# A fused adaLN block on eight cores: modulation loaded first with its shift summed on VectorE, and four tiles of the second branch moved beside the last heads

## The chip, the cores and the metric

The kernel runs on one Trainium2 chip, on all 8 cores, in one launch. Each core takes one of the eight batch elements, so the cores share nothing but the chip. The metric is device time of the slowest core in microseconds (us), as a median over runs.

## What is computed

For one core x is 2048 tokens by 1024 features, and c is one vector of 1024.

```python
mod = (silu(c) @ wmod).reshape(6, 1024)      # sa, ca, ga, sb, cb, gb
h  = layernorm(x) * (1 + ca) + sa
x  = x + gate(ga) * attention(layernorm(h) * gamma + beta)  # 16 heads of 64, softmax, Wo
h  = layernorm(x) * (1 + cb) + sb
x  = x + gate(gb) * (quantised(h) @ ternary_weight.T * scale + bias)
```

`gate` keeps the sign and lifts the size to at least 0.25. `quantised` rounds each token to 8 bits by its own largest absolute value: so a token's whole row must be known before its first quantised value. The ternary weight is packed four to an integer and is unpacked on the chip.

## The kernel before

It is written with an instruction stream for each engine and semaphores between them. Nothing plans the order: on each engine the instructions run as the code lists them, and `wait_ge` holds the whole engine. Tokens are worked in 16 tiles of 128.

**Start.** SyncE's queue issues x tiles 0 to 7 and then 16 tiles of `wmod` (eight for the scale ca, eight for the shift sa). TensorE multiplies the `wmod` tiles by silu(c) in fp32 (L764), ScalarE copies the two results out as `ca1` (L379) and `sa` (L381). GpSimd's queue issues the first query and key weights (`load_qk`), x tiles 8 to 15, and the value weights `wv` and `wv2`. For each pair g of tiles VectorE takes statistics (`stats`, L497), applies the scale (`scale`, L505) and the shift with a running sum (L530), ScalarE squares (`jka`, L388) and writes the twice-normalised tile in bf16 (`yr`, L412), SyncE issues a DMA transpose into `x2T` (L225), and for four tiles together VectorE applies gamma and beta (`gain`, L513). Statistics and scale of the first four pairs run before the loop of ten steps, and a table `AHEAD` says which pairs get their shift in which step. TensorE makes keys and queries of the first head pair (L787) and values (L776) from each block of four tiles; ScalarE takes the values out (`vt`, L371).

**Attention.** There are 8 head pairs and 64 half-units h, each of 8 steps (8 pairs of score matmuls, 8 exponentials of 128x1024, 16 matmuls with the values). Head pair p has h = 8p to 8p+7: four blocks of 512 queries, two heads each. The loop on TensorE over m takes two steps at a time, four m (b = 0 to 3) to one h. It waits for exponential 2m and issues the scores 2m+2 and 2m+3 (`qk`, L828, L829), then matmuls of values (`pv`, L838). Projections of the next head pair (`fill`) lie between, in PSUM bank 7; from h = 58 on there are none. VectorE takes each h out (`head_out`, L584, L585), makes reciprocals (`recip`, L591) and normalises (`normalise`, L596). It also sums the later four parts of the modulation (`mod_sum`, L607), unpacks the ternary weight, and in h = 59 to 62 multiplies Wo by its gate into `wop` (L705), two row blocks to an h.

**Second branch.** After the last head a loop over k runs through the 16 tiles. TensorE makes the output projection of tile k (L956) and the feed-forward matmul of tile k-4 (L972), 16 matmuls each. VectorE adds x (`x1`, L718, which it reads from PSUM), ScalarE squares (L455), VectorE makes the variance, ScalarE the root by logarithm and exponential (L458, L460), VectorE makes `hr` in two instructions (L748, L751) and its largest absolute value (L754), then for the tile before the quantising scales (L739 to L742). ScalarE quantises in two instructions (L468, L471), SyncE issues a transpose into `qT`, GpSimd adds the gated bias (L347), and VectorE adds the feed-forward result (L725), which SyncE stores.

On VectorE a tile of the second branch waits twice for ScalarE, for its square (`s_q2`) and for its root (`s_r3`):

```python
v.scalar_tensor_tensor(x1[:, k % 7, :], bank2(2 * (k % 2)), 1.0, xr[:, k % 4, :],
                       ALU.mult, ALU.add, accum_out=sh[:, k:k + 1]
                       ).then_inc(s_x1, 1)
...
v.wait_ge(s_q2, k + 1)
...
v.wait_ge(s_r3, k + 1)
```

Of the kernel before, what the change touches and what calls it, by code (L numbers as in the profile page):

```python
# [12 lines left out]
D = 1024  # L13
# [3 lines left out]
NP = 8  # L17
# [7 lines left out]
def build_nc():  # L25
# [22 lines left out]
    wos = sb("wos", [128, 4, D], F32, 16)  # L48
    xr = sb("xr", [128, 4, D], F32, 16)
# [7 lines left out]
    zr = sb("zr", [128, 2, D], F32, 88)  # L57
    qT = sb("qT", [128, 4, FC, 128], BF16, 96)
    wv = sb("wv", [128, FC, 512], BF16, 112)
    wst2 = sb("wst2", [128, 2, D], F32, 112)  # L60
    hr = sb("hr", [128, 3, D], F32, 112)
# [6 lines left out]
    x1 = sb("x1", [128, 7, D], F32, 128)  # L68
    macc0 = sb("macc0", [128, D], F32, 156)
    pr = sb("pr", [128, 7, 1024], BF16, 160)  # L70
    scb = sb("scb", [128, FC, 128], F32, 160)
# [6 lines left out]
    yr = sb("yr", [128, 3, D], BF16, 176)  # L78
# [7 lines left out]
    jkb = sb("jkb", [128, 2, D], BF16, 182)  # L86
# [30 lines left out]
    sh = small("sh", [128, NT], F32)  # L117
    ssq = small("ssq", [128, NT], F32)
# [33 lines left out]
    d_t = [sem(f"d_t{i}") for i in range(3)]  # L152
# [7 lines left out]
    d_xr = [sem(f"d_xr{i}") for i in range(4)]  # L160
# [4 lines left out]
    s_scb, s_ca, s_sa = sem("scb"), sem("ca"), sem("sa")  # L165
    s_v1, s_r1, s_t, s_h = sem("v1"), sem("r1"), sem("t"), sem("h")
    s_hq, s_v2, s_r2, s_n2, s_y = sem("hq"), sem("v2"), sem("r2"), sem("n2"), sem("y")
    s_x2, s_kqp, s_kqe = sem("x2"), sem("kqp"), sem("kqe")
# [11 lines left out]

    s_wop, s_x1, s_q2, s_v3, s_r3 = sem("wop"), sem("x1"), sem("q2"), sem("v3"), sem("r3")
# [24 lines left out]

    AHEAD = {0: (0,), 1: (1,), 2: (2,), 3: (3,), 4: (4, 5), 5: (6,), 6: (7,)}

    with nc.Block() as blk:

        @blk.sync
        def _(sy):
            sy.dma_start(cT[:, :], c_h.rearrange("o (k p) -> p (o k)", p=128),
                         allow_slow_non_contiguous=True).then_inc(d_c, 16)
            for i in range(8):
                sy.dma_start(xt[i][:, :], x_h[i * 128:(i + 1) * 128, :]).then_inc(d_x[i], 16)
            for n in range(16):
                if n >= 12:
                    sy.wait_ge(s_acc, n - 11)
                c = slice(D, 2 * D) if n < 8 else slice(0, D)  # L220
                sy.dma_start(wst[n % 12][:, :], wm_h[n % 8 * 128:(n % 8 + 1) * 128, c]  # L221
                             ).then_inc(d_w[n % 12], 16)
            for i in range(NT):
                sy.wait_ge(s_y, i + 1)
                sy.dma_start_transpose(x2T[:, :, i * 128:(i + 1) * 128], yr[:, i % 3, :]  # L225
                                       ).then_inc(d_t[i % 3], 16)
# [32 lines left out]
            for i in range(4):  # L259
                sy.wait_ge(s_wo, 5 + i)  # L260
                sy.dma_start(xr[:, i, :], x_h[i * 128:(i + 1) * 128, :]).then_inc(d_xr[i], 16)

            for k in range(NT + 5):
                if k + 4 < NT:
                    sy.wait_ge(s_x1, k + 1)
                    sy.dma_start(xr[:, k % 4, :], x_h[(k + 4) * 128:(k + 5) * 128, :]
                                 ).then_inc(d_xr[k % 4], 16)
                if k >= 5:
                    i = k - 5
                    sy.wait_ge(s_out, i + 1)  # L270
                    sy.dma_start(out_h[i * 128:(i + 1) * 128, :], x1[:, i % 7, :]
                                 ).then_inc(d_st[i % 7], 16)
                if 1 <= k <= NT:
                    i = k - 1
                    sy.wait_ge(s_q, i + 1)
                    if i >= 4:
                        sy.wait_ge(s_ffp, i - 3)
                    sy.dma_start_transpose(qT[:, i % 4, :, :], q8[:, i % 2, :]
# [5 lines left out]
        def _(g):  # L284
# [14 lines left out]
            g.wait_ge(s_acc, 10)  # L299
            load_qk(0)  # L300
            for i in range(8, NT):
                if i == 12:
                    g.wait_ge(s_acc, 16)
# [5 lines left out]
            g.wait_ge(s_y, 6)  # L309
# [28 lines left out]
            g.wait_ge(s_fe, 58)  # L338
            for kc in range(8):
                if kc >= 4:  # L340
                    g.wait_ge(s_wo, kc - 3)
                g.dma_start(wos[:, kc % 4, :], wo_h[kc * 128:(kc + 1) * 128, :]
                            ).then_inc(d_wo[kc % 4], 16)

            for k in range(NT):
# [664 lines left out]
```

## Time and profile before

| | |
|---|---|
| median of 3 runs | 873.17 us (871.01 to 873.23) |
| profiled execution, its own time | 872.75 us |
| its span on the slowest core (core 2) | 871.0 us |
| spans of the eight cores | 865.8 to 871.0 us |
| busy: TensorE, VectorE, ScalarE, GpSimd | 745.6, 598.1, 672.7, 92.5 us |
| granted TensorE clock, mean | 0.964 |

The span runs from the first to the last instruction of the slowest core; the time of the execution is 1.75 us more. Busy shares are averages over stages with different limits, so the stages have to be read one by one. Every time of day below is in microseconds from the start of the span.

### The profile page before, as it was taken

The page shows a single profiled execution, that of the slowest core. Times are in us where ns is not written, and L with a number is a line of the kernel's source. Part 1 is how long each engine was busy: PE and PEld are TensorE (multiplying, and loading weights), DVE is VectorE, ACT ScalarE, POOL GpSimd, SP SyncE. Part 2 cuts the span into 40 slices and gives each one's busy share as a digit, 9 for nine tenths or more (in the row PEclk, how much of TensorE's full clock was granted, in tenths as well). Part 3 has the DMA queues.
Part 4 walks back from the last instruction along what each step waited for, and adds up shares of the span by engine and source line. Part 5 has one row for each costly group of instructions (what it writes and reads, how often), then busy time and mean ns, then how long its engine had stood idle before and what let it go on. Part 6 is the DMA issues. An engine that isn't in the chain of part 4 may idle for free.

```text
span 871.0 us, 12421 instructions; the slowest of 8 cores (865.8 to 871.0 us)
## 1 busy us (share of the span) xinstructions
PE 745.6 (86%) x3552; PEld 263.4 (30%) x3552; DVE 598.1 (69%) x914; ACT 672.7 (77%) x820; POOL 92.5 (11%) x94
## 2 busy tenths in 40 slices
PE   0850898999999999999998999999999778879877
PEld 0320333333333322323323322322222223334332
DVE  6167754366565667776787878878776566788885
ACT  1014784999999999999998999999999992455542
POOL 2030100000010001001010001001000001332331
PEclk9995899999999999999999999999999988989999
DMA  7999353200040005224243125224213231345534
GB/s 207 317 247 170 49 83 63 37 7 13 14 84 8 13 16 103 64 87 87 83 134 55 55 69 116 56 52 89 81 38 110 77 117 49 92 150 170 156 86 169
DMA packets 85249, 79.98 MB, mean 92 GB/s; under 512 B 63296, under 2 KB 71488, under 8 KB 85184
## 3 DMA queue, kind: packets, MB, share of 16 engines
q1 hardware_dynamic: 59024, 46.16, 19.5%
q0 software_dynamic: 26160, 33.04, 16.7%
q8 instruction: 30, 0.49, 0.2%
q14 instruction: 35, 0.29, 0.1%
HBM read 60.31 MB, written 8.39 MB: 79 GB/s over the span
## 4 chain that ended last, share of the span: by engine, by line
PE 61%; DVE 13%; ACT 8%; DMA 7%; issue 6%; SPq 2%; DVEq 1%; ACTq 1%; POOL 0%; POOLq 0%
PE PS L838 24%; PE PS L828 15%; PE PS L858 11%; ACT pr L440 4%; DMA wst<-wmod 3%; DMA x2T<-yr 3%; PE PS L868 3%; DVE x L718 2%; DVE hr L751 2%; DVE hr L748 2%; ACT jkb L455 2%; PE PS L972 2%; PE PS L879 2%; PE PS L776 2%; SPq L221 1%
## 5 line engine op out<-in xcount | busy, mean ns | idle before, releaser
L440 ACT ACTIVATE pr<-PS,negB 128x1024 bf16<-128x1024 f32 x512 | 528.1, 1122 | 18.2 <-PE PS L829 16.6
L838 PE MATMUL PS<-pr,vt 128*128 128x512 bf16 x1024 | 256.6, 384 | 0.3 <-DVE nq L639 0.2
L838 PEld LDWEIGHTS PS<-pr,vt 128*128 128x128 bf16 x1024 | 87.3, 98 | 153.7 <-issue 78.8
L858 PE MATMUL PS<-x2T,wqk 128*128 128x512 bf16 x464 | 128.8, 380 | 0.6 <-DVE vt L627 0.6
L591 DVE RECIPROCAL rt<-rt 128x256 f32<-128x256 f32 x64 | 111.6, 1745 | 0.3
L584 DVE COPY ot<-PS 64x512 f32<-64x512 f32 x64 | 44.1, 689 | 97.6 <-PE PS L838 96.8
L828 PE MATMUL PS<-q_st,k_st 64*128 64x512 bf16 x256 | 77.2, 381 | 14.6 <-ACT pr L440 13.5
L828 PE MATMUL PS<-q_sw,k_sw 64*128 64x512 bf16 x256 | 76.8, 380 | 7.5 <-ACT pr L440 7.5
L829 PE MATMUL PS<-q_sw,k_sw 64*128 64x512 bf16 x256 | 77.7, 383 | 0.0
L829 PE MATMUL PS<-q_st,k_st 64*128 64x512 bf16 x256 | 77.1, 381 | 0.0
L972 PE MATMUL PS<-wtf,qT 128*128 128x512 bf16 x256 | 61.8, 399 | 16.9 <-DVE x L725 16.9
L956 PE MATMUL PS<-wop,attn 128*128 128x512 bf16 x256 | 60.9, 394 | 7.4 <-DVE x L718 7.2
L455 ACT ACTIVATE jkb<-x 128x1024 bf16<-128x1024 f32 x16 | 16.9, 1057 | 57.6 <-DVE x L718 57.6
L858 PEld LDWEIGHTS PS<-x2T,wqk 128*128 128x128 bf16 x464 | 40.2, 97 | 59.8 <-issue 25.5
L317 POOL DMA_DIRECT2D wst<-wmod x32 | 19.2, 600 | 363.4 <-DVE macc L607 205.8
L764 PE MATMUL PS<-wst,scb 128*128 128x512 f32 x64 | 30.0, 623 | 27.2 <-DMA wst<-wmod 27.2
L347 POOL TENSOR_TENSOR x<-x,gbias 128x1024 f32<-128x1024 f32 x16 | 37.7, 2354 | 123.3 <-DVE hr L751 123.3
L787 PE MATMUL PS<-x2T,wqk 128*128 128x512 bf16 x48 | 14.9, 477 | 39.3 <-DVE x2T L513 39.3
L585 DVE COPY rt<-PS 64x512 f32<-64x512 f32 x64 | 44.1, 689 | 0.9
L776 PE MATMUL PS<-wv,x2T 128*128 128x512 bf16 x192 | 42.9, 379 | 0.0
L972 PEld LDWEIGHTS PS<-wtf,qT 128*128 128x128 bf16 x256 | 25.3, 101 | 52.7 <-issue 27.3
L956 PEld LDWEIGHTS PS<-wop,attn 128*128 128x128 bf16 x256 | 25.6, 101 | 40.9 <-issue 13.5
(118 smaller groups left out, 767.8 us busy)
## 6 DMA issues: line engine op xcount, KB each, us to landing
wst<-wmod POOLq DMA_DIRECT2D x32, 512.0 KB, 4.1
wst<-wmod SPq DMA_DIRECT2D x16, 512.0 KB, 21.7
xr<-x SPq DMA_DIRECT2D x16, 512.0 KB, 3.4
out<-x SPq DMA_DIRECT2D x16, 512.0 KB, 3.4
xt<-x SPq DMA_DIRECT2D x8, 512.0 KB, 13.0
xt<-x POOLq DMA_DIRECT2D x8, 512.0 KB, 8.9
q_sw<-q_st SPq DMA_DIRECT2D x64, 64.0 KB, 2.0
wos<-wo POOLq DMA_DIRECT2D x8, 512.0 KB, 4.9
```

The costliest lines, as they stand in the source:

```text
L347: g.tensor_tensor(x1[:, k % 7, :], x1[:, k % 7, :], gbias[:, :], ALU.add).then_inc(s_xg, 1)
L440: a.activation(pr[:, s % 7, :], bank2(2 * (s % 3)), AF.Exp, bias=negB[:, 4 * (p % 2) + qb:4 * (p % 2) + qb + 1], scale=0.125).then_inc(s_e ...
L584: v.tensor_copy(ot[val, o, :], PS[val, 6, :])
L585: v.tensor_copy(rt[val, o, :], PS[den, 6, :]).then_inc(s_o, 1)
L591: v.reciprocal(rt[:, n % 2, c], rt[:, n % 2, c])
L776: ins = t.matmul(PS[:, bank, :], x2T[:, k, i * 128:(i + 1) * 128], wvh[:, k, :], start=(k == 0), stop=(k == FC - 1))
L828: t.matmul(PS[:, b, :], ke, qe, start=True, stop=True)
L829: t.matmul(PS[:, b + 1, :], ko, qo, start=True, stop=True, tile_position=(64, 0)).then_inc(s_qk, 1)
L838: ins = t.matmul(PS[:, 6, :], vt[:, j + 8 * h, p % 4, m], pr[:, s % 7, c], start=(j == 0 and h == 0), stop=(j == 7 and h == 1))
L858: ins = t.matmul(PS[:, 7, :], wqk[:, up % 2, w, k, :], x2T[:, k, ub * 512:(ub + 1) * 512], start=(k == 0), stop=(k == 7))
L956: ins = t.matmul(PS[:, 2 * (k % 2) + c, :], attn[:, d, k * 128:(k + 1) * 128], wop[:, d, c * 512:(c + 1) * 512], start=(d == 0), stop=(d = ...
L972: ins = t.matmul(PS[:, 4 + 2 * (i % 2) + c, :], qT[:, i % 4, f, :], wtf[:, f, c * 512:(c + 1) * 512], start=(f == 0), stop=(f == FC - 1))
```

## The change

It has two parts, and a new layout of the on-chip memory that gives each tile of several arrays its own place.

**Start.** The `wmod` tiles are issued ahead of x tiles 0 to 7. TensorE multiplies only the eight of the scale; VectorE multiplies and adds those of the shift into `acc`, and TensorE sums `acc` over the partitions with one pair of fp32 matmuls. On GpSimd's queue x 8 to 15 wait for x 3, `wv` for the second transposable tile and `wv2` for the sixth. All pairs now go through one loop: statistics and scale of a pair stand in the step in which its shift stands. `gain` is split: VectorE takes four of eight chunks, ScalarE (`gain_act`) the other four. `yr` has seven buffers for three.

**Second branch.** Wo is multiplied by its gate in h = 58 and 59, four row blocks each. In h = 60 to 63 TensorE makes the output projection of tile h-60 in two halves through bank 7 (`out_half`), and VectorE adds x to each. In h = 61 to 63 and behind the last head the variance, root, `hr` and scales of tiles 0 to 3 follow. GpSimd quantises these four tiles. The loop behind the last head starts at tile 4. `xr` has two buffers for four, `zr` one for two.

```diff
-            for i in range(8):
-                sy.dma_start(xt[i][:, :], x_h[i * 128:(i + 1) * 128, :]).then_inc(d_x[i], 16)
             for n in range(16):
...
+            for i in range(8):
+                sy.dma_start(xt[i][:, :], x_h[i * 128:(i + 1) * 128, :]).then_inc(d_x[i], 16)
...
-            g.wait_ge(s_acc, 10)
+            g.wait_ge(s_acc, 8)
             load_qk(0)
+            g.wait_ge(d_x[3], 16)
             for i in range(8, NT):
...
+            g.wait_ge(s_y, 2)
             g.dma_start(wv[:, :, :], wv_h[:, 0:512].rearrange("(k r) c -> r k c", r=128)
                         ).then_inc(d_v[0], 16)
+            g.wait_ge(s_y, 6)
             g.dma_start(wv2[:, :, :], wv_h[:, 512:1024].rearrange("(k r) c -> r k c", r=128)
                         ).then_inc(d_v[1], 16)
...
             for k in range(NT):
+                if k < 4:
+                    g.wait_ge(s_as, k + 1)
+                    if k >= 1:
+                        g.wait_ge(s_qp, k)
+                    g.tensor_scalar(zr[:, :], hr[k % 3][:, :], asc[:, k:k + 1], MAGIC,
+                                    ALU.mult, ALU.add).then_inc(s_zp, 1)
...
+                    g.tensor_scalar(q8[:, k % 2, :], zr[:, :], MAGIC, None, ALU.subtract
+                                    ).then_inc(s_qp, 1)
...
+                if s >= 8 * 61 and s % 8 == 1:
+                    square2(s // 8 - 61)
+                if s >= 8 * 61 and s % 8 == 4:
+                    root2(s // 8 - 61)
...
+            for k in range(8):
+                n = 8 + k
+                v.wait_ge(d_w[n % 12], 16 * (n // 12 + 1))
...
+                    v.scalar_tensor_tensor(acc[:, :], wst[n % 12][:, :], sc[:, k:k + 1], acc[:, :],
+                                           ALU.mult, ALU.add).then_inc(s_sm, 1)
...
+            for it in range(11):
                 if it < 8:
+                    stats(it, 0)
+                    stats(it, 1)
+                if it in (3, 5, 7):
+                    b = (it - 3) // 2
+                    gain(slice(512 * b, 512 * b + 512))
...
+                if h >= 61:
+                    variance(h - 61, True)
                 if h >= 2:
...
+                if h >= 61:
+                    second_norm(h - 61)
+                    scales(h - 61)
...
+                if h >= 60:
+                    k = h - 60
+                    v.wait_ge(d_xr[k % 2], 16 * (k // 2 + 1))
+                    for c in range(2):
+                        cs = slice(512 * c, 512 * c + 512)
+                        v.wait_ge(s_woh, 2 * k + c + 1)
+                        v.scalar_tensor_tensor(x1[k][:, cs], PS[:, 7, :], 1.0, xr[k % 2][:, cs],
+                                               ALU.mult, ALU.add,
+                                               accum_out=(sh, shx)[c][:, k:k + 1]
+                                               ).then_inc((s_xh, s_x1)[c], 1)
             head_out(63)
+            variance(3, True)
             recip(31, 0)
             recip(31, 1)
             normalise(31)
...
+            second_norm(3)
+            scales(3)
...
+            def out_half(h, c, ds):
...
+                for d in ds:
+                    if d == 0:
+                        if k == 0 and c == 0:
+                            t.wait_ge(s_wo, 8)
+                            t.wait_ge(s_at, 29)
+                        t.wait_ge((s_x1, s_xh)[c], k + c)
+                    ins = t.matmul(PS[:, 7, :], attn[:, d, k * 128:(k + 1) * 128],
+                                   wop[:, d, c * 512:(c + 1) * 512],
+                                   start=(d == 0), stop=(d == NP - 1))
+                if ds[-1] == 7:
+                    ins.then_inc(s_woh, 1)
...
                         pv(8 * h - 2)
                         pv(8 * h - 1)
                     fill(h, range(0, 3))
+                    out_half(h, 0, range(0, 3))
                 elif b == 1:
                     fill(h, range(3, 5))
                     norm(h - 1)
                     fill(h, range(5, 8))
+                    out_half(h, 0, range(3, 8))
                 elif b == 2:
...
                     for s in range(8 * h, 8 * h + 3):
                         pv(s)
+                    out_half(h, 1, range(0, 4))
                     values(h, range(0, 4))
                 else:
...
                     for s in range(8 * h + 3, 8 * h + 6):
                         pv(s)
+                    out_half(h, 1, range(4, 8))
...
-            for k in range(NT + 4):
+            for k in range(4, NT + 4):
```

`variance`, `second_norm` and `scales` are the old instructions of the second branch (L729 to L755) under names; `variance` adds the sums of the two halves first.

## Rows read from the trace of the kernel before

**Rows 1.** Stages: busy us of each engine, granted clock, DMA share, GB/s.

```profile
151.80:686.40 534.60, 511.95 (x2612) 167.93 (x2610) 375.80 (x510) 512.88 (x573) 34.51 (x53) 1.00 0.26 60
...
727.30:847.60 120.30, 98.81 (x422) 41.66 (x420) 98.42 (x176) 57.89 (x88) 35.24 (x15) 0.94 0.43 127
```

**Rows 2.** Chain of waits, start: start us, us, what.

```profile
19.35 25.40 DMA wst<-wmod
...
67.92 13.49 DMA x2T<-yr
```

**Rows 3.** Timeline of ScalarE, start: the shift, and the first exponentials.

```profile
57.24 1.02 ACT L381 ACTIVATE sa<-PS 128x1024 f32<-128x1024 f32 x1 [15.76 <-PE PS L764]
...
151.83 3.12 ACT L440 ACTIVATE pr<-PS,negB 128x1024 bf16<-128x1024 f32 x3
```

**Rows 4.** Groups of instructions by line and shape, 0 to 140 us.

```profile
L497 DVE BATCH_NORM_STATS2 bst<-xt 128x6 f32<-128x512 f32 x32 | 20.1, 683 | 2.8 <-DMA xt<-x 2.4 <-issue 0.4
...
L505 DVE SCALAR_TENSOR_TENSOR xt<-xt,mv,ca 128x1024 f32<-128x1024 f32 x16 | 19.6, 1280 | 17.7 <-ACT ca L379 17.4 <-issue 0.3
L412 ACT ACTIVATE yr<-xt,nm,r 128x1024 bf16<-128x1024 f32 x16 | 19.1, 1234 | 13.0 <-DVE nm L547 7.3 <-DMA x2T<-yr 5.7
...
L371 ACT ACTIVATE vt<-PS 128x512 bf16<-128x512 f32 x19 | 9.8, 585 | 0.7 <-PE PS L776 0.7
```

**Rows 5.** Timeline of TensorE, start.

```profile
31.44 8.82 PE L764 MATMUL PS<-wst,scb 128*128 128x512 f32 x20 [0.43 <-DMA wst<-wmod]
...
143.58 3.40 PE L787 MATMUL PS<-x2T,wqk 128*128 128x512 bf16 x8 [3.17 <-DVE x2T L513]
```

**Rows 6.** The transposes of L225.

```profile
DMA to landing us min/median/max: 3.0/3.2/13.5
```

**Rows 7.** Timeline of TensorE, last heads and second branch.

```profile
686.42 0.39 PE L828 MATMUL PS<-q_st,k_st 64*128 64x512 bf16 x1
...
690.36 0.37 PE L828 MATMUL PS<-q_st,k_st 64*128 64x512 bf16 x1 [1.40 <-ACT pr L440]
...
690.90 1.47 PE L838 MATMUL PS<-pr,vt 128*128 128x512 bf16 x6
...
736.50 5.30 PE L956 MATMUL PS<-wop,attn 128*128 128x512 bf16 x16 [4.17 <-DVE x L718]
...
760.37 3.61 PE L956 MATMUL PS<-wop,attn 128*128 128x512 bf16 x16 [0.58 <-DVE x L718]
```

**Rows 8.** One stretch of the second branch, columns as in the first group.

```profile
735.00:740.00 5.00, 3.50 (x10) 1.32 (x11) 3.14 (x10) 2.78 (x5) 1.38 (x1) 0.72 0.32 105
```

**Rows 9.** Timeline of ScalarE, last heads: 25 exponentials without a gap.

```profile
683.08 25.22 ACT L440 ACTIVATE pr<-PS,negB 128x1024 bf16<-128x1024 f32 x25
```

**Rows 10.** Timeline of VectorE, end of the heads, and small scales.

```profile
721.79 0.69 DVE L584 COPY ot<-PS 64x512 f32<-64x512 f32 x1 [4.35 <-PE PS L838]
...
723.29 3.36 DVE L591 RECIPROCAL rt<-rt 128x256 f32<-128x256 f32 x2
...
770.18 0.16 DVE L741 RECIPROCAL asc<-arc 128x1 f32<-128x1 f32 x1
```

**Rows 11.** Chain of waits, second branch.

```profile
727.33 1.24 DVE x L718 x2
728.65 1.16 ACT jkb L455 x2
...
730.52 0.29 ACT lv L458
...
731.20 1.30 DVE hr L748
...
735.13 1.23 DVE x L718 x2
...
759.00 1.24 DVE x L718 x2
```

**Rows 12.** The bias add on GpSimd, page of the profile.

```profile
L347 POOL TENSOR_TENSOR x<-x,gbias 128x1024 f32<-128x1024 f32 x16 | 37.7, 2354 | 123.3 <-DVE hr L751 123.3
```

More of the change, by code:

```diff
@@ L47, in build_nc @@
     wop = sb("wop", [128, FC, D], BF16, 0)
-    wos = sb("wos", [128, 4, D], F32, 16)
-    xr = sb("xr", [128, 4, D], F32, 16)
+    wos = [sb(f"wos{i}", [128, D], F32, (80, 84, 112, 116)[i]) for i in range(4)]
+    xr = [sb(f"xr{i}", [128, D], F32, (120, 156)[i]) for i in range(2)]
     attn = sb("attn", [128, NP, S], BF16, 32)
@@ L67, in build_nc @@
     k_sw = sb("k_sw", [128, 2, 1024], BF16, 152)
-    x1 = sb("x1", [128, 7, D], F32, 128)
+    x1 = [sb(f"x1_{i}", [128, D], F32, (16, 20, 24, 28, 128, 136, 144)[i]) for i in range(7)]
     macc0 = sb("macc0", [128, D], F32, 156)
     pr = sb("pr", [128, 7, 1024], BF16, 160)
+    acc = sb("acc", [128, D], F32, 164)
     scb = sb("scb", [128, FC, 128], F32, 160)
@@ L77, in build_nc @@
     sa = sb("sa", [128, D], F32, 172)
-    yr = sb("yr", [128, 3, D], BF16, 176)
+    yr = [sb(f"yr{i}", [128, D], BF16, (176, 178, 180, 140, 142, 156, 158)[i]) for i in range(7)]
     macc1 = sb("macc1", [128, D], F32, 182)
@@ L117, in build_nc @@
     sh = small("sh", [128, NT], F32)
+    shx = small("shx", [128, 4], F32)
     ssq = small("ssq", [128, NT], F32)
@@ L151, in build_nc @@
     d_x = [sem(f"d_x{i}") for i in range(NT)]
-    d_t = [sem(f"d_t{i}") for i in range(3)]
+    d_t = [sem(f"d_t{i}") for i in range(7)]
     d_qk = [sem(f"d_qk{i}") for i in range(2)]
@@ L159, in build_nc @@
     d_wo = [sem(f"d_wo{i}") for i in range(4)]
-    d_xr = [sem(f"d_xr{i}") for i in range(4)]
+    d_xr = [sem(f"d_xr{i}") for i in range(2)]
     d_qt = [sem(f"d_qt{i}") for i in range(4)]
@@ L506, in scale, with gain @@
                                            ALU.subtract, ALU.mult).then_inc(s_t, 1)
-            def gain(b, c, last):
+            def gain(c):
                 for i in range(c.start // 128, c.stop // 128):
-                    v.wait_ge(d_t[i % 3], 16 * (i // 3 + 1))
-                for k in range(FC):
+                    v.wait_ge(d_t[i % 7], 16 * (i // 7 + 1))
+                for k in range(4):
                     ins = v.tensor_scalar(x2T[:, k, c], x2T[:, k, c], gcol[:, k:k + 1],
                                           bcol[:, k:k + 1], ALU.mult, ALU.add)
-                if last:
-                    ins.then_inc(s_x2, 1)
@@ L518, in _ @@
[L518 to L537 removed]
+                ins.then_inc(s_x2, 1)
@@ L538, in _ @@
+            v.wait_ge(d_gb, 32)
+            for it in range(11):
+                if it < 8:
+                    stats(it, 0)
+                    stats(it, 1)
+                if it in (3, 5, 7):
+                    b = (it - 3) // 2
+                    gain(slice(512 * b, 512 * b + 512))
+                if 1 <= it < 9:
+                    g = it - 1
+                    c = slice(2 * g, 2 * g + 2)
+                    v.wait_ge(s_hq, 2 * g + 2)
                     v.scalar_tensor_tensor(mm2[:, c], sh[:, c], 1.0 / D / D, sh[:, c],
@@ L781, in _ @@
                 t.wait_ge(s_x2, b + 1)
+                t.wait_ge(s_xa, b + 1)
                 c = slice(b * 512, (b + 1) * 512)
```

364 lines of the change are left out of this document (198 added, 166 removed).

## The prediction

> **What bounds the kernel now.** I read the stages first, then the chain of waits at both ends, then the timelines of the engines on it. Three regimes appear. From the first exponential at 151.83 [rows 3] to half-unit 60 at 686.42 [rows 7] TensorE is busy 512 of 535 us and ScalarE 513 [rows 1]: neither part of the change touches this stretch but for the Wo products, so I carry its 534.6 us over unchanged. Behind the heads, 727.33 to 847.6, no engine is full: VectorE 98 of 120 us, TensorE 99, ScalarE 58 [rows 1]. There the chain goes round between VectorE and ScalarE: x1, square, variance, root, two `hr`, maximum, next x1. The first x1 starts at 727.33, the fifth at 759.00 [rows 11], so a tile costs 7.9 us, and TensorE's 32 matmuls (2 x 3.61 less overlap [rows 7], about 7.0) hide behind it. The start is a chain of loads: `wmod` until 44.75, then a transpose of 13.49 us [rows 2], with the shift only at 57.24 + 1.02 [rows 3].
>
> **The start, step by step.** Before, x and all `wmod` land by about 46 and TensorE still has seven `wmod` tiles to multiply, at 8.82 / 5 = 1.76 us each [rows 5]: 44.9 + 12.3 = 57.2, which is where `sa` starts.
> - Shift. 24 tiles in about 46 us are 1.9 us each, so the sixteenth could land at 31; if loads finish in bunches (one took 25.40 [rows 2]) it is as late as 46. The query and key weights now move in the middle of the stream. I take 40. Then one VectorE product, 1.28 by a neighbour of the same form [rows 4], one fp32 pair, 1.76 or twice that after idling, and the copy, 1.02 [rows 3]: `sa` at 46 instead of 58.
> - What this costs. Statistics and scale of four pairs ran before under the loads; now all eight pairs do everything in one row on VectorE: 4 x 0.683 + 2 x 1.28 + 2 x 1.28 [rows 4] and small ones, 8.0 us a pair. x 1 lands at about 44.5, pair 0 is shifted at 51, pair 2 at 67, and the statistics of pair 3 end at 69.7.
> - `gain` 0 waits for four transposes. They are issued to 66.5, under the loads of x 8 to 15 and `wv`; a transpose takes 3.2 us alone and 13.5 under such a load [rows 6]. `wv2` is now held back, so I take 72 as landing, a wait of 2.3 us. Queued behind this wait are the variance and scale of the next pairs, and ScalarE's half of `gain` waits likewise. First projections at 74. VectorE's half of a gain is two thirds of a microsecond per pair. Pair 3's squares end at 81.
> - From then ScalarE sets the pace. A step with values, root, `yr`, squares and either `gain` or key copies is 4 x 0.585 + 1.0 + 2 x 1.23 + 2 x 1.16 + 2.0 [rows 4, 11] = 10.1 us. A `gain` chunk on ScalarE is not in the trace: between 0.25 (half the 0.585 of a PSUM copy of that size [rows 4]) and 0.585; I take 0.5, as the form is the same size. Working through steps 4 to 7, the first without values, gives 8 + 10.5 + 10 + 11 (it waits for transposes): 120.5. The last `yr` is at 126.5, its transpose 3.5 later, `gain` 2 us: 132. The last key projection starts there instead of at 143.58 [rows 5], and the first exponential came 8.25 us behind it [rows 3, 5]: 140.2. **Gain 11.6 us**, bounds 4 (`wmod` at 46 and a full 13.5 for the transposes) and 19 (31 and no wait).
>
> **Wo products.** Four at 1.2 us in h = 58 and 59 on VectorE, which idles more than 2 us an h there; the last ends at 688.6 in the old time of day, where TensorE wants it at 687.9. 0.7 us on the path.
>
> **Heads 60 to 63 (old time of day).** TensorE per half-unit: four score pairs at 0.54 (690.36 to 690.90), 16 value matmuls at 0.235 (1.47 for six) [rows 7], and now 16 projections at 0.216 (3.61 / 16, less the pipelined end): 9.4 us against 8 before, when exponentials at 25.22 / 25 = 1.01 us [rows 9] set the pace. h = 60 starts at 686.42, with 0.9 us of waits its second half is out of TensorE at 696.7, and x1 of tile 0 is done at 697.5.
>
> From h = 61 a loop closes. TensorE's second half of tile k needs bank 7, which VectorE frees only with the first half of x1, and this stands behind `second_norm` and `scales` of tile k-1 in VectorE's order. These wait for ScalarE's root, which stands behind three exponentials behind the square, which waits for x1 of tile k-1, whose second half TensorE makes last in the h before. Round once: TensorE's 4 + 4 projections, a score group and six value matmuls 3.7; half of x1 0.8; square 1.2; three exponentials 3.0; root 0.65 (730.52 to 731.20 [rows 11]); `second_norm` 3.95 (731.20 to 735.13 [rows 11]); scales 0.5 (three of 0.16 [rows 10]); half of x1 0.8: **14.6 us per half-unit** against 8.0. The halves of x1 aren't in the trace: I take 0.69 of a copy of 512 [rows 10] and its read; the bound above is a full 1.24 [rows 11], 0.5 more each. Reciprocal and normalise lie beside the exponentials and cost nothing here. TensorE idles some 4 us in each of the three. Where it idled 4.17 us before, 16 matmuls then took 5.30 instead of 3.61 [rows 7], with a mean granted clock of 0.72 [rows 8], the lower level of 1.2 GHz for part of it. That is 1.7 us more in a link of the loop. What waits behind: `head_out` is not late, but scores are, so ScalarE's exponentials starve too.
>
> x1 of tile 3: 697.5 + 3 x (14.6 + 1.7) = 746.4. Then, in VectorE's order, `head_out` 1.4 and variance 0.9, two reciprocals and normalise 4.04 (723.29 to 727.33 [rows 10, 11]), `second_norm` 3.95, scales 0.5, x1 of tile 4 1.24 and 0.3 of waits: 12.4. x1 of tile 4 ends at 758.8; before it ended at 759.00 + 1.24 = 760.2 [rows 11]. **Gain 1.4 us**, where four tiles at 7.9 us, 31.6, were taken out. Bounds: 22.4 if the loop stays open and the heads run at 9.4 (3 x 6.9 more), and a loss of 3 with 1.24 for each half of x1.
>
> **The rest of the second branch** keeps its order and its 110.8 us. GpSimd's two extra instructions a tile have no price in the trace; bounds are ScalarE's 1.24 form and its own 2.354 [rows 12], so three take at most 7.1 us of 16 and hide. Four `xr` buffers to two: the load is issued a tile and more ahead, hidden.
>
> Speaking against that: after tile 3's scales GpSimd still has three instructions when tile 4's `hr` begins on VectorE. In the rows GpSimd starts only behind the second `hr` [rows 11, 12], so no row shows the two together. The Trainium skill, SBUF — State Buffer, "Who interferes with whom", says that a VectorE instruction with two SBUF inputs and a GpSimd one that reads SBUF exclude each other. By it one instruction would wait for the remainder of another.
>
> **Sum** against the profiled execution: span 871.0 - 11.6 - 1.4 = 858.0, and 1.75 outside the span: 859.8. Its time of 872.75 stands 0.4 below the median of 873.17, so 860 as a median.
>
> **Rivals.**
> - *The loop stays open* (the first half of x1 finds bank 7 free in time, ScalarE's root comes early): heads at 9.4 us, 21 us better, 839. Against it: the order in the code is fixed and each link has a row. 0.08.
> - *The loads are kinder*: `sa` and x 1 at 37, transposes never waited for; 7 us better, 853. For it: fewer loads beside the transposes. 0.14.
> - *TensorE's clock costs more*: at 1.2 GHz through all of the 3.7 us link and into the first projections of tile 4, 2 us more each h; 866. 0.11.
> - *The engines' exclusion* just named, priced by GpSimd's row: one wait of 2.354 on the path [rows 12], 862. 0.04.
> - *Slower*: the transposes. If those of each of the first two blocks take the 13.5 us [rows 6] instead of about 5, because `wv2` and x 8 to 15 run beside them, `gain` 0 ends 8 us later and `gain` 1 another 8: with the head stretch as forecast 876. It decides from a combined delay of 13 us on. Against it: with loads finished the median is 3.2. 0.06.
> - *Likeliest*, as summed: 860, own range 854 to 866. 0.57.
>
> Two runs of this kernel that differ by under 0.3%, 2.6 us, can't be told apart. Faster has all but the last rival and the edge of the clock's, 0.92; within 0.3% 0.03; slower 0.05. The range must leave out no more than 2 in 10: 844 to 868 cuts off the open loop's 0.08 and the transposes' 0.06, and holds both bounds of the start (852.4 and 867.6) and the clock's rival.
>
> **What the new profile would show.** Right: `sa` at about 46; first transposed block multiplied at 74; first exponential near 140; in h = 61, 62 and 63 a wait of 4 us of TensorE's L-line of `out_half` on VectorE's x1, and half-units of 15 to 16 us; gaps between exponentials; x1 of tile 4 some 13 us earlier than before; 7.9 us a tile from there. Wrong: half-units below 11 us, a first exponential before 133 or after 148, or tiles of over 8.2 us.
>
> **What would make it wrong** above all is one link of the loop: if `x1`'s first half need not wait for the root, the head term is worth 21 us more.

## The result, and the profile after

| | before | after |
|---|---|---|
| median of the runs | 873.06 us (871.01 to 873.23) | 883.24 us (881.45 to 884.76) |
| span, slowest core | 871.0 us (core 2) | 882.9 us (core 7) |
| granted TensorE clock, mean | 0.964 | 0.940 |

The change makes the kernel slower: the ratio is 1.0116, 95% interval 1.0086 to 1.0147. The forecast was 860. Some executions fall into a slower state: the medians in us, here and below, are over all executions, and the ratios leave the slow ones out. On the slowest cores the 11.9 us divide into 8.7 up to the first exponential (151.83 [rows 3] to 160.57), 1.7 from there to x1 of tile 4 (759.00 [rows 11] to 769.41) and 1.5 behind it. As a mean of the eight cores the first exponential comes 6.4 us later (149.5 to 155.9).

**Start.** ScalarE's timeline (start us, us, engine, line, ...; in brackets the idle time before and what ended it), against [rows 3]:

```profile
44.01 1.02 ACT L402 ACTIVATE sa<-PS 128x1024 f32<-128x1024 f32 x1 [17.05 <-PE PS L857]
...
81.04 2.93 ACT L395 ACTIVATE x2T<-x2T,bcol,gcol 128x512 bf16<-128x512 bf16 x4 [12.73 <-DMA x2T<-yr]
...
160.57 3.12 ACT L482 ACTIVATE pr<-PS,negB 128x1024 bf16<-128x1024 f32 x3
```

The gains of the four blocks on VectorE:

```profile
81.05 1.38 DVE L557 TENSOR_SCALAR x2T<-x2T,gcol,bcol 128x512 bf16<-128x512 bf16 x4 [13.41 <-DMA x2T<-yr]
103.75 1.38 DVE L557 TENSOR_SCALAR x2T<-x2T,gcol,bcol 128x512 bf16<-128x512 bf16 x4 [5.42 <-DMA x2T<-yr]
129.24 1.38 DVE L557 TENSOR_SCALAR x2T<-x2T,gcol,bcol 128x512 bf16<-128x512 bf16 x4 [6.38 <-DMA x2T<-yr]
147.69 1.38 DVE L557 TENSOR_SCALAR x2T<-x2T,gcol,bcol 128x512 bf16<-128x512 bf16 x4 [6.03 <-DMA x2T<-yr]
```

TensorE's first projection before, in the line that [rows 5] leave out, and then TensorE after:

```profile
90.56 6.03 PE L787 MATMUL PS<-x2T,wqk 128*128 128x512 bf16 x16 [33.42 <-DVE x2T L513]
```

```profile
84.11 5.68 PE L880 MATMUL PS<-x2T,wqk 128*128 128x512 bf16 x16 [40.20 <-ACT x2T L395]
...
102.05 8.71 PE L868 MATMUL PS<-wv,x2T 128*128 128x512 bf16 x32 [4.92 <-DMA wv<-wv]
...
151.17 3.57 PE L880 MATMUL PS<-x2T,wqk 128*128 128x512 bf16 x8 [3.54 <-ACT x2T L395]
```

The transposes, against [rows 6], and two windows of the same core (length, busy us of TensorE, its weight loads, VectorE, ScalarE, GpSimd, granted clock, DMA share, GB/s):

```profile
DMA to landing us min/median/max: 3.1/5.5/19.4
```

```profile
60.00:70.00 10.00, 0.00 (x0) 0.00 (x0) 7.57 (x13) 5.66 (x12) 0.00 (x0) 0.50 1.37 127
70.00:80.00 10.00, 0.00 (x0) 0.00 (x0) 0.00 (x0) 0.00 (x0) 0.00 (x0) 0.50 1.37 130
...
716.00:721.00 5.00, 3.77 (x11) 1.01 (x12) 0.99 (x5) 1.21 (x2) 4.40 (x3) 0.54 0.00 0
```

The shift is there at 44.01 (forecast 46, before 57.24). Then the transposes of tiles 0 to 3 lie beside the load of `wv`: from 70 to 80 no compute engine does anything, the DMA engines are fully taken and move only 130 GB/s. The first gain's wait of 13.41 us is 8.3 to 14.3 on the eight cores. Three more gains wait 5.4 to 6.4 us each; the last of these waits, 6.03, isn't due to the value loads, as run 9 below has it too (6.06) with an eighth of them. TensorE waits 4.92 for `wv2`. From the first projection to the first exponential go 76.5 us, before 61.3 (90.56 to 151.83).

**Last heads.** TensorE, against [rows 7] (score matmuls L921 that open h = 61, 62 and 63, and the output projection L988), then ScalarE and VectorE:

```profile
705.61 0.39 PE L921 MATMUL PS<-q_sw,k_sw 64*128 64x512 bf16 x1
...
717.23 1.87 PE L988 MATMUL PS<-wop,attn 128*128 128x512 bf16 x4 [4.33 <-DVE x L812]
...
723.83 0.39 PE L921 MATMUL PS<-q_st,k_st 64*128 64x512 bf16 x1
...
734.94 1.86 PE L988 MATMUL PS<-wop,attn 128*128 128x512 bf16 x4 [3.82 <-DVE x L812]
...
741.22 0.39 PE L921 MATMUL PS<-q_sw,k_sw 64*128 64x512 bf16 x1
```

```profile
719.79 2.12 ACT L482 ACTIVATE pr<-PS,negB 128x1024 bf16<-128x1024 f32 x2 [5.53 <-PE PS L922]
724.81 1.06 ACT L463 ACTIVATE jkb<-x 128x1024 bf16<-128x1024 f32 x1 [2.90 <-DVE x L812]
```

```profile
711.75 1.28 DVE L692 SCALAR_TENSOR_TENSOR hr<-x,m,cb 128x1024 f32<-128x1024 f32 x1
...
716.38 0.69 DVE L812 SCALAR_TENSOR_TENSOR x<-PS,xr 128x512 f32<-128x512 f32 x1
...
769.41 1.22 DVE L829 SCALAR_TENSOR_TENSOR x<-PS,xr 128x1024 f32<-128x1024 f32 x1
...
774.80 3.17 DVE L695 SCALAR_TENSOR_TENSOR hr<-hr,r,sbr 128x1024 f32<-128x1024 f32 x1
...
779.21 1.21 DVE L829 SCALAR_TENSOR_TENSOR x<-PS,xr 128x1024 f32<-128x1024 f32 x1
```

The loop closes as written: `hr`, maximum and scales, 711.75 to 716.38, then half of x1, then TensorE. The half-units are 18.2 and 17.4 us long. And GpSimd, beside the slow `hr`:

```profile
769.60 1.12 POOL L353 TENSOR_SCALAR zr<-hr,asc 128x1024 f32<-128x1024 f32 x1 [11.08 <-DVE asc L708]
770.93 2.77 POOL L358 TENSOR_SCALAR q<-zr 128x1024 bf16<-128x1024 f32 x1 [0.22 <-POOL zr L353]
773.67 3.22 POOL L361 TENSOR_TENSOR x<-x,gbias 128x1024 f32<-128x1024 f32 x1
```

### The profile page after: what moved, and what is told of

It reads as the page before. It is cut to its first block, busy times and chain, and to the rows that moved or that the text cites. A ratio compares the mean times of both kernels' runs of the same rounds, so it can differ in the third digit from the quotient of the medians.

```text
span 882.9 us, 12424 instructions; the slowest of 8 cores (874.6 to 882.9 us)
## 1 busy us (share of the span) xinstructions
PE 743.2 (84%) x3524; PEld 259.3 (29%) x3524; DVE 604.2 (68%) x910; ACT 673.1 (76%) x828; POOL 108.8 (12%) x102
## 3 DMA queue, kind: packets, MB, share of 16 engines
q0 software_dynamic: 26160, 33.04, 17.4%
## 4 chain that ended last, share of the span: by engine, by line
PE 62%; DVE 14%; ACT 7%; issue 6%; DMA 6%; SPq 2%; DVEq 2%; ACTq 1%; POOLq 0%
PE PS L931 24%; PE PS L921 14%; PE PS L951 11%; PE PS L868 3%; ACT pr L482 3%; DVE hr L695 3%; PE PS L961 2%; DMA xt<-x 2%; DVE hr L692 2%; DMA x2T<-yr 2%; SPq L225 2%; PE PS L972 2%; DVE x L829 2%; ACT jkb L463 2%; DMA wv<-wv 2%
## 5 line engine op out<-in xcount | busy, mean ns | idle before, releaser
L921 PE MATMUL PS<-q_st,k_st 64*128 64x512 bf16 x256 | 77.2, 381 | 12.4 <-ACT pr L482 11.3
L921 PE MATMUL PS<-q_sw,k_sw 64*128 64x512 bf16 x256 | 77.7, 384 | 5.8 <-ACT pr L482 5.6
L463 ACT ACTIVATE jkb<-x 128x1024 bf16<-128x1024 f32 x16 | 16.9, 1057 | 62.1 <-DVE x L829 46.7
L868 PE MATMUL PS<-wv,x2T 128*128 128x512 bf16 x192 | 47.3, 406 | 9.2 <-DMA wv<-wv 4.9
L1068 PE MATMUL PS<-wop,attn 128*128 128x512 bf16 x192 | 43.4, 379 | 0.0
L732 DVE TENSOR_REDUCE nq<-PS 128x1 f32<-128x512 f32 x30 | 20.8, 692 | 22.0 <-PE PS L961 22.0
L659 DVE SCALAR_TENSOR_TENSOR macc<-wst,sc,macc 128x1024 f32<-128x1024 f32 x28 | 34.7, 1239 | 0.0
## 6 DMA issues: line engine op xcount, KB each, us to landing
xt<-x SPq DMA_DIRECT2D x8, 512.0 KB, 22.1
```

Source lines behind the costliest of these rows:

```text
L868: ins = t.matmul(PS[:, bank, :], x2T[:, k, i * 128:(i + 1) * 128], wvh[:, k, :], start=(k == 0), stop=(k == FC - 1))
L921: t.matmul(PS[:, b, :], ke, qe, start=True, stop=True)
L1068: ins = t.matmul(PS[:, 2 * (k % 2) + c, :], attn[:, d, k * 128:(k + 1) * 128], wop[:, d, c * 512:(c + 1) * 512], start=(d == 0), stop=(d = ...
```

## The experiments

All stand in one table, in the order of the text below. Ratios are to the kernel before, run beside each (its median was 871.1 to 875.5). The last four columns are times of day as means of the eight cores of the profiled execution: the starts of the first projection, the first exponential, the last exponential and the last x1. The same old start gave a first exponential of 149.5, 152.8, 152.3 and 147.8 in four kernels, so differences under 5 us in that column mean little by themselves.

| kernel | us | ratio, 95% | proj. | exp. | last exp. | last x1 |
|---|---|---|---|---|---|---|
| before | 873.06 | | 89.1 | 149.5 | 715.6 | 844.1 |
| after | 883.24 | 1.0116 | 83.4 | 155.9 | 743.8 | 853.4 |
| 1 new start alone | 877.77 | 1.0030 (1.0017 to 1.0042) | 83.9 | 154.2 | 719.4 | 846.8 |
| 2 branch alone | 878.45 | 1.0038 (1.0024 to 1.0052) | 91.7 | 152.8 | 739.6 | 849.5 |
| 3 `wv` behind the transposes | 878.88 | 1.0036 (1.0003 to 1.0069) | 74.1 | 146.4 | 733.0 | 842.5 |
| 4 half of x1 first | 863.99 | 0.9877 (0.9840 to 0.9914) | 82.4 | 151.8 | 726.5 | 832.1 |
| 5 as 4, old start | 862.26 | 0.9834 (0.9801 to 0.9866) | 90.8 | 152.3 | 727.0 | 832.9 |
| 6 as 4, all loads held | 863.38 | 0.9856 (0.9831 to 0.9882) | 75.3 | 152.7 | 727.3 | 832.9 |
| 7 as 4, `wv` before x 8 to 15 | 862.49 | 0.9843 (0.9816 to 0.9869) | 81.3 | 150.3 | 724.9 | 830.5 |
| 8 as 4, gains on VectorE | 867.57 | 0.9913 (0.9885 to 0.9942) | 80.8 | 155.6 | 731.1 | 836.3 |
| 9 as 4, small value loads | 854.49 | 0.9794 (0.9762 to 0.9825) | 74.8 | 142.6 | 717.0 | 822.6 |
| 10 as 5, small value loads | 852.12 | 0.9766 (0.9744 to 0.9788) | 82.5 | 142.7 | 717.3 | 823.2 |
| 11 as 5, tile 3 on ScalarE | 861.99 | 0.9861 (0.9771 to 0.9952) | 87.9 | 147.8 | 722.3 | 826.0 |
| 12 new start, staggered | 854.75 | 0.9804 (0.9776 to 0.9833) | 73.6 | 146.2 | 720.9 | 824.6 |
| 13 as 9, gains later | 859.03 | 0.9842 (0.9816 to 0.9868) | 80.6 | 150.1 | 724.8 | 830.4 |
| 14 as 12, gains later | 857.34 | 0.9833 (0.9807 to 0.9860) | 80.2 | 149.7 | 724.5 | 828.2 |
| 15 after, gains later | 892.88 | 1.0214 (1.0178 to 1.0251) | 89.3 | 159.6 | 748.0 | 857.6 |
| 16 as 11, `wv2` held | 851.29 | 0.9775 (0.9740 to 0.9811) | 83.2 | 143.3 | 718.1 | 821.8 |

**1 and 2. Each part alone.** Run 1 is the kernel before with the new start (its loads, statistics loop, gains and `yr` buffers); run 2 the changed kernel with the old one.

> The kernel before with the new start alone (modulation first, shift on VectorE, gain shared with ScalarE, weights held back); the second branch is the old one. Theory: the whole loss sits in the start: first exponentials 5 to 9 us later than before, 878 to 882, and the second branch is as before. Rival: the start lost only because of its slowest core; then within 2 us of before, 871 to 875.

> The changed kernel with the old start; only the second branch of four tiles beside the last heads is new. Theory: the loop of half-units 61 to 63 costs 17 to 18 us each and gives back all of the 31.6 us taken out, and the exclusion of VectorE and GpSimd costs 1.9 once: 873 to 877. Rival: moving the four tiles gains something and the start alone loses it: 860 to 868.

Either part alone is 0.3 to 0.4% slower. So the start isn't the whole loss, as I had expected of run 1, and run 2 lies above its 873 to 877. The new start reaches its first projection 5 us earlier and the first exponential 5 later; the branch takes 696.7 us from first exponential to last x1, against 694.6.

**3. Where the transposes' wait comes from.**

```diff
-            g.wait_ge(s_y, 2)
+            g.wait_ge(d_t[3], 16)
             g.dma_start(wv[:, :, :], ...
```

> The changed kernel, the first value weights issued only when the transposes of tiles 0 to 3 have landed. Theory (transposes and the casting weight loads share the DMA engines' time): these transposes land near 70 instead of 81, first projections start at 73 to 76 instead of 84, and the first values then wait for the weights until about 80 to 85; total 3 us less to 3 us more than the changed kernel. Rival (four transposes in a row are slow by themselves, or the tail of x holds them): landing stays at 78 or later.

With `wv` out of their way the first projection comes at 74.1, where the prediction had it, 9.3 us earlier than with the change. VectorE's first gain, core 4:

```profile
73.88 1.75 DVE L557 TENSOR_SCALAR x2T<-x2T,gcol,bcol 128x512 bf16<-128x512 bf16 x4 [1.33 <-DMA x2T<-yr]
```

The load, not the transposes themselves, made the wait. The kernel's time falls by 4.4 us only, though the last x1 comes 10.9 us earlier in the mean: the slowest core sets the time, and here the spans lie far apart, from 859.5 to 874.9 us.

**4. The order inside the loop of the heads.** In VectorE's order:

```diff
+                if h >= 60:
+                    add_half(h - 60, 0)
                 if h >= 61:
                     second_norm(h - 61)
                     scales(h - 61)
...
                 if h >= 60:
-                    k = h - 60
...
-                    for c in range(2):
...
+                    add_half(h - 60, 1)
```

> The changed kernel, but on VectorE the first half of x1 of tile k stands ahead of hr and scales of tile k-1, not behind them. Theory (the loop through bank 7 and the root): TensorE's 4 us waits in half-units 61 to 63 go, its clock stays up, half-units take 10 to 12 us instead of 17 to 18: 15 to 21 us less than the changed kernel, 862 to 868. Rival (the head stretch is bound by the work of TensorE or VectorE itself): under 5 us less.

First exponential to last x1 falls from 697.5 to 680.3 us. TensorE's first matmuls of a half-unit's projection, run 4, core 3, then the one wait that is left:

```profile
701.02 0.81 PE L992 MATMUL PS<-wop,attn 128*128 128x512 bf16 x3
...
711.91 0.81 PE L992 MATMUL PS<-wop,attn 128*128 128x512 bf16 x3
...
723.12 0.81 PE L992 MATMUL PS<-wop,attn 128*128 128x512 bf16 x3
...
729.86 1.02 PE L992 MATMUL PS<-wop,attn 128*128 128x512 bf16 x4 [0.81 <-DVE x L716]
```

Half-units of 10.9 and 11.2 us for 18.2 and 17.4. The loop is shown, and it was worth 17 us.

**5. The old start under that.**

> This is the change with its second branch and x1's first half ahead of the statistics, under the START of the kernel before (x loaded ahead of the modulation, TensorE sums the shift, value weights unheld). If the new start's loss is what the earlier runs say (first exponential 155.9 us as the mean of the eight cores with the change, 152.8 with the old start in the branch-alone run), this run is 3 us shorter than the same kernel with the new start (863.99 us): 861, ratio 0.984. If the new start is worth what was forecast (11.6 us), it is 875.

862.26 against 863.99; the intervals overlap. No gain of the new start shows under these heads.

**6 and 7. Loads held, loads moved.** Run 6: `wv` waits for tile 3's transpose, `wv2` for tile 7's, `load_qk(1)` for tile 15's. Run 7: `wv` is issued ahead of x 8 to 15, so that x's loads, which don't cast, lie beside the first transposes.

> The half-first kernel with all three late weight loads taken out of the transposes' way: the first value weights wait for tile 3's transpose, the second for tile 7's, and pair 1's key and query weights for tile 15's. Theory (transposes and the casting weight loads of GpSimd's queue slow one another): first projection at 74 us, gain waits behind the first below 3 us, TensorE waits for the second value weights instead (issue at about 85, landing 13: at 98 us against a need at 90), first exponential (mean of the cores, 151.8 in the half-first kernel) at 144 to 147, time 856 to 859. Rival (the transposes are slow by themselves, because two are issued per 8 us cycle): gain waits stay at 5 to 6 us, time 861 or more.

> The half-first kernel with the first value weights issued ahead of x's tiles 8 to 15 on GpSimd's queue instead of after pair 0's normalised rows: the transposes of tiles 0 to 3 then lie beside x's loads, which do not cast. If only casting loads slow them, they land at 70 to 73 us and the first projection starts at 74; if any load that moves 2 MB does, they land at 76 to 82 and the gain is under half. Tiles 8 to 15 then come about 8 us later than now, needed from 83 us on: no wait if they are complete by 85. Time 857 by the first, 862 by the second.

Run 6 missed its 856 to 859. The waits of the first three gains are gone (1.25, 1.08 and 0.79 us on core 2) and the first projection is 7 us earlier than in run 4, but the first exponential is not: TensorE waits for `wv2` instead (core 2), 10.81 us.

```profile
87.28 7.07 PE L873 MATMUL PS<-wv,x2T 128*128 128x512 bf16 x32 [1.80 <-DMA wv<-wv]
...
105.59 9.59 PE L873 MATMUL PS<-wv,x2T 128*128 128x512 bf16 x31 [10.81 <-DMA wv<-wv]
```

Run 7, core 5, windows and transposes:

```profile
65.00:70.00 5.00, 0.00 (x0) 0.00 (x0) 5.00 (x9) 3.77 (x5) 0.00 (x0) 0.50 1.02 331
70.00:75.00 5.00, 0.00 (x0) 0.00 (x0) 1.22 (x4) 1.18 (x4) 0.00 (x0) 0.50 1.21 251
```

```profile
DMA to landing us min/median/max: 3.1/4.6/16.9
```

The first projection is at 81.3. The value load, issued at 49.20, takes at most 13.7 us and has landed by 62.9; the first transpose is issued at 59.62 and takes 16.9. So transposes are late beside plain loads too: that the load casts isn't needed.

**8. ScalarE's half of the gains undone.** `gain` on VectorE takes all eight chunks, `gain_act` goes.

> The half-first kernel with the gains of all eight chunks back on VectorE (ScalarE's four of 0.73 us per block taken away, VectorE 2.8 us per block instead of 1.4). If ScalarE sets the pace from pair 3 on, as the prediction said, the last key projection comes 2 to 5 us earlier (ScalarE loses 3 x 2.9 us ahead of pair 7's rows, VectorE gains 3 x 1.4) and the time falls to 860 to 862. If VectorE or the transposes set it, nothing changes or it rises by 1 to 3 us: 864 to 867.

The ratio is 0.9913 for run 4's 0.9877, with intervals that overlap: not faster, as it would be if ScalarE's share of the gains set the pace. The four chunks cost ScalarE 2.93 us a block and save VectorE 1.3 (eight take 2.67 in the old start, four 1.38).

**9 and 10. Without the contention.** Both starts with an eighth of the value loads. They leave out seven eighths of the value weights, so their values are not the reference's; TensorE's work is the same:

```diff
-            g.dma_start(wv[:, :, :], wv_h[:, 0:512].rearrange("(k r) c -> r k c", r=128)
+            g.dma_start(wv[:, 0, :], wv_h[0:128, 0:512]
...
-                    ins = t.matmul(PS[:, bank, :], x2T[:, k, i * 128:(i + 1) * 128], wvh[:, k, :],
+                    ins = t.matmul(PS[:, bank, :], x2T[:, k, i * 128:(i + 1) * 128], wvh[:, 0, :],
```

> The half-first kernel (new start) with the two loads of value weights cut to one chunk of 128 rows each (256 KB instead of 2 MB; that chunk stands in for all eight in the value products, so v is not the reference's; all TensorE work stays). If contention with those loads is all that made the new start fail, the run does what the prediction's chain said: transposes of tiles 0 to 3 landed by 72 to 73 us, first projection at 74, gain waits below 2 us but for the last and the one beside pair 1's weights, first exponential at 140 to 144 us (mean of the cores; 151.8 in the half-first kernel), time 852 to 856. If something else in the new order costs as well (the order of ScalarE's work, the clock after waits), the first exponential stays at 147 or later.

> The same cut of the value weights under the OLD start (half-first heads). The old start's transposes of tiles 0 to 3 came at 80 to 90 us, mostly behind those loads; so it should gain little: first exponential at 149 to 152 us (152.3 with the whole loads), time 859 to 862. The distance to the run with the new start and the small loads is what the new start is worth without the contention: forecast 11.6 us for the change, 8 to 11 here. If the old start gains as much as the new one, contention was no reason for the loss.

The new start now comes close to what the prediction's chain said: 74.8 and 142.6, forecast 74 and 140.2. But the old start gains as much, against what I expected, and comes to 142.7. Contention is a tax on both; the new order is worth nothing without it as well. First and last normalised pair, block 2's gain and the first exponential, on ScalarE, core 2 of run 9 and then of run 10:

```profile
54.81 2.37 ACT L431 ACTIVATE yr<-xt,nm,r 128x1024 bf16<-128x1024 f32 x2 [1.74 <-DVE nm L595]
...
112.35 2.93 ACT L395 ACTIVATE x2T<-x2T,bcol,gcol 128x512 bf16<-128x512 bf16 x4 [1.22 <-DMA x2T<-yr]
...
124.93 2.37 ACT L431 ACTIVATE yr<-xt,nm,r 128x1024 bf16<-128x1024 f32 x2 [0.41 <-DVE nm L595]
...
142.58 3.12 ACT L482 ACTIVATE pr<-PS,negB 128x1024 bf16<-128x1024 f32 x3
```

```profile
64.50 2.37 ACT L428 ACTIVATE yr<-xt,nm,r 128x1024 bf16<-128x1024 f32 x2 [1.74 <-DVE nm L578]
...
127.74 2.37 ACT L428 ACTIVATE yr<-xt,nm,r 128x1024 bf16<-128x1024 f32 x2 [0.41 <-DVE nm L578]
...
144.37 3.12 ACT L470 ACTIVATE pr<-PS,negB 128x1024 bf16<-128x1024 f32 x3
```

Pair 0 is 9.7 us earlier in the new start, pair 7 only 2.8. Seven pairs take 70.1 us against 63.2. As means of the eight cores pair 0 is 8.3 us earlier and pair 7 is 1.4. The new order puts three gains of 2.93 us and their waits into ScalarE's row; that this is where the lead goes is argued from these lines, and no run isolates it. A last piece goes behind pair 7: from there to the first exponential are 17.65 us against 16.63. The old start makes the gain of the last block in two halves, the first before the last pair is transposed; the change makes it in one, behind the last transpose. That this costs the 1 us is argued too.

**11. The engines' exclusion.** Tile 3 is quantised by ScalarE, behind tile 4's root, so GpSimd adds the bias to tile 3 earlier:

```diff
-                if k < 4:
+                if k < 3:
                     g.wait_ge(s_as, k + 1)
...
-                if k >= 5:
+                if k >= 4:
                     i = k - 1
                     a.wait_ge(s_as, i + 1)
```

> Old start and half-first heads (862.26 us), with tile 3's two quantising passes on ScalarE, behind tile 4's root, instead of GpSimd, so that GpSimd adds the bias to tile 3 about 5 us earlier and tile 4's second pass has the buffers to itself. Theory (two SBUF inputs on VectorE and GpSimd exclude one another): that pass takes 1.28 us instead of 3.17, x1 of tile 5 starts 7.9 us after tile 4's instead of 9.8, time 860.4. If the pass is slow for another reason it stays at 3.2 and the time at 862.

VectorE, core 5 of run 11, where the changed kernel had 3.17:

```profile
748.24 1.28 DVE L675 SCALAR_TENSOR_TENSOR hr<-hr,r,sbr 128x1024 f32<-128x1024 f32 x1
```

The instruction is back at 1.28, and from last exponential to last x1 go 103.7 us for 105.9. The run's time, with a wide interval, says nothing about 2 us.

**12. Staggered loads.** `wv` and x 8 to 11 first; `wv2` and x 12 to 15 wait for tile 3's transpose; with the edit of run 11.

> The new start with the loads arranged around the transposes (half-first heads, tile 3 quantised by ScalarE): first value weights, then x's tiles 8 to 11; the second value weights and x's tiles 12 to 15 wait for tile 3's transpose. Transposes of tiles 0 to 3 then lie beside nothing after 65 us. If contention sets the start: first projection at 72 to 75 us, no wait for the second value weights, gain waits below 3 us but beside pair 1's weights, first exponential at 141 to 146 us, time 852 to 856, the best of all. If the time goes back later all the same (as with all loads held, 863.4 us), the first exponential stays above 148 and the time at 859 or more.

The time, 854.75, and the first projection, 73.6, are as expected, and TensorE doesn't wait for `wv2`. The gains do wait, against what I expected; block 1's on VectorE, core 5:

```profile
96.51 1.38 DVE L560 TENSOR_SCALAR x2T<-x2T,gcol,bcol 128x512 bf16<-128x512 bf16 x4 [7.64 <-DMA x2T<-yr]
```

The loads moved out of the way of block 0's transposes lie beside those of block 1.

**13 to 15. The gains behind the rows.** On VectorE the gain moves from ahead of the pair's variance to behind its shift, on ScalarE from ahead of `yr` to behind the squares.

> The new start with small value loads (854.49 us, first exponential 142.6 as the mean of the cores), with the gains of the first three blocks moved on VectorE and ScalarE from ahead of the next pairs' rows to behind them. Theory (waiting gains stand in front of the rows: 3 to 4 us at block 0, 3 to 4 us at block 2): pair 2's normalised rows come at 70.6 instead of 76, the last pair's 6 to 8 us earlier, but block 0's gain starts up to 4 us later, so the first exponential comes at 136 to 140 us, time 848 to 852. Rival (ScalarE's own work sets the pace, 11 us a pair): rows come no earlier from pair 3 on, first exponential 142 to 144, time 854.

> The staggered kernel (854.75 us, first exponential 146.2) with the same move. If the waiting gains cost it what they cost with the small loads: first exponential 140 to 143, time 849 to 852. If the transposes beside loads are what the last rows wait for, nothing: 854 to 856.

> The change itself (883.24 us; first projection 83.4, first exponential 155.9 as means of the cores) with this move alone. The 13 us wait of both engines at block 0 then holds up no rows: pairs 2 and 3 go on beside it. Theory: first projection unchanged (82 to 84, the transposes stay slow), pair 3's rows 8 to 12 us earlier, later gain waits go away, first exponential 146 to 150, time 874 to 878. If contention alone sets it (more transposes queue behind the same loads), the first exponential stays above 153 and the time at 880 or more.

I expected all three to be faster, and none is. The medians are 4.5, 2.6 and 9.6 us longer than with the gains in front, and the first exponential comes 7.5, 3.5 and 3.7 us later. Clear of noise is only run 15; in the other two the intervals of the ratios overlap. ScalarE in run 13, core 7:

```profile
78.84 2.91 ACT L395 ACTIVATE x2T<-x2T,bcol,gcol 128x512 bf16<-128x512 bf16 x4
...
85.83 0.60 ACT L411 ACTIVATE k_st<-PS 128x512 bf16<-128x512 f32 x1 [4.08 <-PE PS L884]
...
90.00 2.37 ACT L428 ACTIVATE yr<-xt,nm,r 128x1024 bf16<-128x1024 f32 x2 [0.37 <-DVE nm L592]
```

The gain comes later, so the projection does; ScalarE takes keys out in front of the next pair's rows and waits 4.08 us for them. So in one row, as these lines have it, the gain and the rows wait for each other whichever stands first.

**16. The old start with one load held.**

```diff
+            g.wait_ge(d_t[0], 32)
             g.dma_start(wv2[:, :, :], ...
```

> The old start (half-first heads, tile 3 quantised on ScalarE: 861.99 us, first projection 87.9, first exponential 147.8 as means of the cores) with one edit: the second value weights wait for tile 3's transpose. Theory (the old start too pays for transposes of tiles 0 to 3 beside these loads; with small loads its first projection came at 82.5 and its first exponential at 142.7): first projection 83 to 85, the held load lands 10 to 13 us after about 82, in time for its products at 97; first exponential 143 to 146, time 853 to 857, equal to the staggered new start. Rival (only the amount moved counts, not when): first exponential 147 or later, time 860 or more, and the new order with staggered loads is worth 5 us or more.

GpSimd's queue, core 5, then TensorE, and the transposes:

```profile
80.51 0.89 POOL L313 DMA_DIRECT2D wv<-wv  x1 [23.04 <-DMA x2T<-yr]
```

```profile
84.67 6.05 PE L860 MATMUL PS<-x2T,wqk 128*128 128x512 bf16 x16 [30.75 <-DVE x2T L546]
...
97.90 7.07 PE L849 MATMUL PS<-wv,x2T 128*128 128x512 bf16 x32
```

```profile
DMA to landing us min/median/max: 3.0/3.5/10.8
```

`wv2`, issued at 80.51, is there at 97.90 without a wait. Of the kernels that load all value weights this is the fastest, 2.25% below the kernel before, and its start is the old one. Against run 12 the intervals overlap, and against run 11, the same kernel without the hold, too. What the hold alone is worth is read from the means only: 83.2 for 87.9 at the first projection, 143.3 for 147.8 at the first exponential.

## Why the prediction was wrong

The predicted span was 858.0, the measured one 882.9. By its own terms: start 20.3 us (8.7 later instead of 11.6 earlier), heads 3.1 (1.7 later instead of 1.4 earlier), rest 1.5 (forecast unchanged).

- **Shift.** Right: 44.01 for 46; pair cycle of 8 us right (7.92).
- **The step that failed: "I take 72 as landing, a wait of 2.3 us."** It was 13.41, and the transposes were there at 81.05. I had the row, 3.2 alone and 13.5 under a load [rows 6], and the load, `wv`, which the change issues at pair 0's `yr`, right beside these very transposes; I then reasoned from `wv2` being held. Run 3 shows that this load makes the wait (1.33 us without it). The price was in the text as the rival of 876, at 0.06 and "from a combined delay of 13 us on": gain 0 was 11.1 us over, gain 1 waited 5.4.
- **From first projection to first exponential** I summed 66.2 us and got 76.5: later transposes beside `wv2` and pair 1's weights, and TensorE waiting for `wv2`, whose hold I had taken as a relief only. In run 9, without most of this, it was 67.8 (142.6 - 74.8), close to the chain's sum.
- **The comparison.** The old start also paid for transposes under loads. I priced the old one as measured, tax included, and the new one free of it. Runs 9 and 10 take the tax of the value loads from both, and the 11.6 us are 0.1 (142.7 - 142.6).
- **A `gain` chunk on ScalarE**, 0.5 from bounds 0.25 and 0.585: 0.73 (2.93 / 4), outside the bounds.
- **The loop of the heads.** Mechanism right: waits of 4.33, 3.82 and 4.26 us on VectorE's x1, halves of x1 at 0.69, second normalisation and scales 4.63 for 4.45. Mis-sized was the link behind the wait: 717.23 to 723.83 is 6.6 us for 3.7 + 1.7, at a granted clock of 0.54 in that window, near the lower level of 1.2 GHz, behind TensorE's wait of 4.33. The normalising, which the prediction said costs nothing, put 0.56 us between root and `hr` in h = 61 (711.19 to 711.75). Half-units 18.2 and 17.4 for 16.3. The rival that the clock costs up to 2 us more came about here.
- **The exclusion**, given 0.04, happened on top: `hr` 3.17 for 1.28, GpSimd's add 3.22 for 2.35, and tile 5's x1 9.80 us behind tile 4's instead of 7.9. The Trainium skill, SBUF — State Buffer, "Who interferes with whom", calls the port pair that VectorE and GpSimd share an exclusive lock. The trace agrees: GpSimd's add runs from 773.67 to 776.89, and `hr` ends 1.08 us behind it, at 777.97. The exclusion should have been a term of the sum, since GpSimd's three instructions begin at tile 3's scales and `hr` of tile 4 follows 4 us behind. It accounts for the rest's 1.5 us: the pass alone is 1.89 longer, and run 11 takes that back.
- **The largest gain in reach** stood at the prediction's end as what could make it wrong: the first half of x1 need not wait for the root. It took an edit of the order (run 4) and gave 17 us, where I had said 21. (That bound of the head stretch adds up to 22.1, 1.4 + 3 x 6.9, and not to 22.4.)

Not settled: whether another order of the new start would keep its 8 to 10 us, and which part of the order loses them; with the gains in front, behind and on VectorE alone they are lost.

## What to carry to other kernels

When a change moves a start forward, price what its transfers meet in the new place, and take the same tax off the old start before comparing. A transpose that a whole engine waits for should have no large load queued beside it: hold the load until the transpose has landed, but only one that isn't needed for a load's length after. In a loop over two in-order engines, put first the instruction that frees the shared bank, and the long chain behind it.

## What the hardware showed

- A DMA transpose of 128x1024 bf16 lands 3.0 to 3.2 us after its issue when no load runs, and up to 19.4 beside the casting value load and the end of x's (the changed kernel), up to 16.9 when all but 3.3 us of that are beside x's plain loads (run 7); the transpose ahead of it in its queue is part of these times. The Trainium skill, DMA: Bandwidth & Descriptors, "Queues, rings and completion order", says that each DMA engine takes turns packet by packet between its queues; the runs agree in so far as the transposes of SyncE's queue slow under a load of GpSimd's queue, and fall back when it is gone.
- GpSimd's multiply-and-add over 128x1024 with an fp32 result takes 1.12 us, its subtraction with a bf16 result 2.77. The two differ in operation and type, and no run shows which of them costs.
- ScalarE needs 0.73 us for 128x512 from bf16 to bf16 on chip with scale and bias from a column, more than the 0.585 of a copy of that size out of PSUM.
